# Causal attention with context copy and division behind the fourth key tile, and six instead of ten block stores on SyncE

## The diff under test

In the causal attention, ScalarE's context copy of the previous group (`take`) and VectorE's division of the group before that (`divide`) stood between the weights of the second and of the third key tile, and now stand behind those of the fourth. In the experts' pass SyncE stores the last 6 blocks instead of the last 10. GpSimd stores 67 instead of 63; the last four of these count on a semaphore of their own, `s_late`. GpSimd doesn't wait for them at the end of the pass; SyncE, ScalarE and GpSimd do in the attention, where they wait for `s_last`.

```diff
@@ pass_causal, ScalarE
             for n in range(NG * B):
                 weigh(n // NG, n % NG, 0)
                 weigh(n // NG, n % NG, 1)
+                weigh(n // NG, n % NG, 2)
+                weigh(n // NG, n % NG, 3)
                 if n >= 1:
                     take((n - 1) // NG, (n - 1) % NG)
-                weigh(n // NG, n % NG, 2)
-                weigh(n // NG, n % NG, 3)
@@ pass_causal, VectorE
                 weigh(n // NG, n % NG, 0)
                 weigh(n // NG, n % NG, 1)
+                weigh(n // NG, n % NG, 2)
+                weigh(n // NG, n % NG, 3)
                 if n >= 2:
                     divide((n - 2) // NG, (n - 2) % NG)
-                weigh(n // NG, n % NG, 2)
-                weigh(n // NG, n % NG, 3)
@@
-LAST_BLOCKS = 10
+LAST_BLOCKS, LATE_BLOCKS = 6, 4
@@ pass_experts, GpSimd
             for j in range(NSLOT - LAST):
                 row = pool.value_load(slot_row[0:1, j:j + 1], min_val=0, max_val=ROWS - P)
                 pool.wait_ge(s_y, j + 1)
-                nc.gpsimd.dma_start(io["sorted"][bass.ds(row, P), :], y[j % NY]).then_inc(s_yout[j % NY], 16)
+                nc.gpsimd.dma_start(io["sorted"][bass.ds(row, P), :], y[j % NY])\
+                    .then_inc(s_yout[j % NY] if j < NSLOT - NY else env.s_late, 16)
             for i in range(NY):
-                pool.wait_ge(s_yout[i], 16 * ((NSLOT - LAST - i + NY - 1) // NY))
+                pool.wait_ge(s_yout[i], 16 * ((NSLOT - NY - i + NY - 1) // NY))
@@ pass_attend, SyncE, ScalarE and GpSimd (each at its place)
             sp.wait_ge(env.s_last, 16 * LAST_BLOCKS)
+            sp.wait_ge(env.s_late, 16 * LATE_BLOCKS)
```

More of the change, by code:

```diff
@@ L2844, in _ @@
             act.wait_ge(env.s_last, 16 * LAST_BLOCKS)
+            act.wait_ge(env.s_late, 16 * LATE_BLOCKS)
             for x in slots():
@@ L2954, in _ @@
             pool.wait_ge(env.s_last, 16 * LAST_BLOCKS)
+            pool.wait_ge(env.s_late, 16 * LATE_BLOCKS)
             for x in slots():
@@ L3145, in build @@
         env.cs = env.early[1][:, env.heads.end:env.heads.end + (NT - 1) * GC].rearrange("p (n c) -> p n c", c=GC)
-        env.s_blank, env.s_blank_z, env.s_last = keep.sem("blank"), keep.sem("blank_z"), keep.sem("last")
+        env.s_blank, env.s_blank_z, env.s_last, env.s_late = (
+            keep.sem(n) for n in ("blank", "blank_z", "last", "late"))
         env.planes = env.x.rearrange("p n d -> p (n d)")[:, BLANK * D:BLANK * D + 5 * SEQ].rearrange("p (n t) -> p n t", n=5)
```

## What the kernel has to compute

```python
def _attention(x, wq, bq, wk, bk, wv, bv, wo, bo):          # first block
    ...
    scores = jnp.einsum('bhqd,bhkd->bhqk', q, k) / jnp.sqrt(jnp.float32(D))
    causal = jnp.tril(jnp.ones((s, s), jnp.float32))
    att = jax.nn.relu(scores) * causal
    att = att / (jnp.sum(att, axis=-1, keepdims=True) + 1e-09)
    ctx = jnp.einsum('bhqk,bhkd->bhqd', att, v)
    ...

def _L1_ffn_ref(x, W_qkv, b_qkv, W_gate, b_gate, W_experts, b_experts):   # last block
    ...
    attn = jax.nn.softmax(attn, axis=-1)
    attn_out = jnp.einsum('bhqk,bkhd->bqhd', attn, v).reshape(B, S, D)
    gate = jax.nn.softmax(x @ W_gate + b_gate, axis=-1)
    top_g, top_i = jax.lax.top_k(gate, TOP_K)
    combine = jnp.sum(jax.nn.one_hot(top_i, E, dtype=x.dtype) * top_g[..., None], axis=2)
    expert_out = jnp.einsum('bsd,edf->bsef', x, W_experts) + b_experts
    moe_out = jnp.einsum('bsef,bse->bsf', expert_out, combine)
    return attn_out + moe_out
```

## The kernel as it stood

| what | value |
|---|---|
| median of 3 runs | 2060.64 us (2057.02 to 2064.02) |
| profiled execution: its time, its span | 2060.01 us, 2058.2 us |
| TensorE matmul busy | 1869.3 us (91%) |
| VectorE busy | 1481.3 us (72%) |
| ScalarE busy | 940.9 us (46%) |
| GpSimd busy | 973.6 us (47%) |
| mean granted TensorE clock | 0.952 |

### One profiled run, no edit

One profiled execution on the slowest core, in us unless ns is written; L12 is line 12 of the kernel. 1 busy time (PEld: TensorE's weight loads), 2 busy tenths in 40 slices (PEclk: granted clock), 3 DMA queues, 4 the chain that ended last, 5 costly groups with the idle time before them and its releaser, 6 DMA issues. The chain is left out here.

```text
span 2058.2 us, 36255 instructions
## 1 busy us (share of the span) xinstructions
PE 1869.3 (91%) x10746; PEld 1188.1 (58%) x10746; DVE 1481.3 (72%) x4018; ACT 940.9 (46%) x2116; POOL 973.6 (47%) x1650
## 2 busy tenths in 40 slices
PE   7997997999799999799999688689797899999997
PEld 5886773444688888577776332588574233333332
DVE  3334896666477777699998488577666899988981
ACT  1112564555212212344443244355452477777777
POOL 3554564555333333233332121188545766666662
PEclk9997999999899999999999899699897799999999
DMA  4331668777100000695000200168766544443420
GB/s 135 115 116 35 159 168 208 150 151 146 47 1 1 1 1 1 264 414 219 1 1 1 64 11 11 39 176 206 197 210 161 95 97 99 104 93 91 94 69 27
DMA packets 241801, 215.00 MB, mean 104 GB/s; under 512 B 117210, under 2 KB 216316, under 8 KB 241500
## 3 DMA queue, kind: packets, MB, share of 16 engines
q1 hardware_dynamic: 232268, 187.35, 34.6%
q0 software_dynamic: 9360, 25.57, 3.8%
HBM read 108.04 MB, written 103.12 MB: 103 GB/s over the span
## 5 line engine op out<-in xcount | busy, mean ns | idle before, releaser
L2860 ACT ACTIVATE attend_w<-ps 128x512 f32<-128x512 f32 x512 | 281.8, 596 | 96.9 <-PE ps L2730 94.6
L3067 DVE TENSOR_REDUCE attend_mx<-ps 128x1 f32<-128x512 f32 x448 | 282.1, 681 | 37.8 <-PE ps L2714 36.6
L2714 PE MATMUL ps<-keep_x,keep_o 96*128 96x512 bf16 x512 | 203.8, 412 | 6.8 <-DVE attend_mx L3064 2.7
L2730 PE MATMUL ps<-keep_o,keep_x 99*128 99x512 bf16 x512 | 191.6, 384 | 8.1 <-DMA keep_o<-attend_nparts 5.4
L1009 DVE SCALAR_TENSOR_TENSOR keep_early<-ps,first_causal 128x512 f32<-128x512 f32 (+3 forms) x256 | 110.6, 483 | 64.3 <-PE ps L901 60.4
L2714 PEld LDWEIGHTS ps<-keep_x,keep_o 96*128 96x128 bf16 x512 | 48.7, 99 | 187.0 <-DVE attend_mx L3067 116.6
L987 POOL TENSOR_TENSOR keep_early<-keep_early,first_causal 128x128 f32<-128x128 f32 x256 | 111.9, 460 | 93.9 <-ACT keep_early L961 92.9
L1215 PE MATMUL ps<-mlp_zT,keep_early 128*128 128x128 f32 x1056 | 128.4, 280 | 8.0 <-ACT mlp_zT L1257 8.0
L2748 PE MATMUL ps<-attend_w,keep_early 128*17 128x512 f32 x1024 | 135.5, 598 | 0.0
L961 ACT ACTIVATE keep_early<-ps 128x512 f32<-128x512 f32 (+3 forms) x256 | 98.6, 440 | 76.4 <-PE ps L901 74.5
L1215 PEld LDWEIGHTS ps<-mlp_zT,keep_early 128*128 128x128 f32 x1056 | 122.1, 194 | 16.0 <-ACT mlp_zT L1257 16.0
(11 more groups left out here) (401 smaller groups left out, 4441.2 us busy)
## 6 DMA issues: line engine op xcount, KB each, us to landing
sorted<-keep_x SPq DMA_DIRECT2D x3, 14720.0 KB, 75.2
tok_xin<-in_xk SPq DMA_DIRECT2D x64, 256.0 KB, 2.6
qk_parts<-qkv_parts SPq DMA_DIRECT2D x33, 384.0 KB, 3.2
qk_parts<-moe_parts SPq DMA_DIRECT2D x32, 384.0 KB, 3.2
sorted<-moe_zn POOLq DMA_DIRECT2D x63, 128.0 KB, 2.6
keep_o<-qk_parts SPq DMA_DIRECT2D x16, 384.0 KB, 4.6
keep_x<-qk_parts SPq DMA_DIRECT2D x16, 384.0 KB, 5.9
moe_zs<-sorted SPq DMA_DIRECT2D x45, 128.0 KB, 2.5
```

What stands on the lines that cost most here:

```text
L2714: nc.tensor.matmul(ps[:, bank, :], qs[0:R, x.buf(0), h, t * P:(t + 1) * P], ks[0:R, x.buf(0), h, :], start=True, stop=True).then_inc(s_msc, 1)
L2730: nc.tensor.matmul(ps[:, SC + i % RING, :], ks[:, x.buf(2), HG * g + j, kt * P:(kt + 1) * P], qs[:, x.buf(2), HG * g + j, :], start=True, ...
L2860: nc.scalar.activation(w[:, j, kt % 2, :], ps[:, SC + (HG * k + j) % RING, :], ACT.Exp)\
L3067: nc.vector.tensor_reduce(mx[:, t, k:k + 1], ps[:, MX + (at + 1) % RING, :], AX, ALU.max)\
```

## Measured

Run time stayed within half a per cent, down by 0.36%.

The changed kernel takes 2051.93 us (median of 8 runs, 2050.21 to 2055.42), the kernel before, in 8 runs, 2059.91 us (2057.02 to 2064.02): 8.0 us less, a ratio of 0.9964 with a 95% interval of 0.9952 to 0.9975. The profiled execution of the changed kernel took 2050.21 us, its span is 2048.6 us (2058.2 before).

What follows compares the result with a forecast made beforehand. The prediction took TensorE's score-bank waits in the causal attention and SyncE's ten closing stores in the experts' pass as what decides the time: 2060.6 - 8.7 - 4.1 = 2047.8 us, range 2042 to 2054.

Steps and rivals of the forecast that it cites:

- one of its two terms: The forecast's two savings: 8.7 us in the causal attention and 4.1 us at the end of the experts' pass.
- The ring of five banks: Causal attention: third-tile weights no longer start behind the context copy, so TensorE waits less for score banks; 0.28 us a group, 8.7 us.
- The copy and the division, forecast to fall into idle time: Causal attention: moved behind the fourth tile, they (0.17 + 0.25 + 0.42 us) fall where both engines idled for 1.8 us.
- the pass ends with that queue: End of the experts' pass: SyncE's store queue sets the end; six stores instead of ten save 4.1 us.
- The forecast counted GpSimd as done with its last issue: End of the experts' pass: GpSimd issues four more stores until about 1568.7 us, so it ends before SyncE.
- The rival for a slower kernel: Attention: division delays next groups by some 0.2 us each, GpSimd's late stores cost several us; about 2068 us, slower 0.03.
- The forecast 12.8 us: Whole kernel: the forecast saving, 8.7 us from the causal attention and 4.1 us from the end of the experts' pass.

## Review

### Why the prediction was right in its direction and range, and wrong in one of its two terms

The main cause of the measured 8.0 us is one wait removed from the causal attention. TensorE stood 0.40 us in each head group, 12.3 us in 31 waits, until ScalarE had freed a score bank, since the context copy on ScalarE, and the division on VectorE beside it, stood ahead of the third key tile's weights. With the copy and the division behind the fourth tile that wait is gone, and a group takes 5.87 us instead of 6.18. With this half of the change alone the kernel took 2050.55 us, ratio 0.9957; with the stores' half alone 2058.1 us, ratio 0.9996.

Point by point:

- The ring of five banks, forecast to give 0.28 us a group and 8.7 us in all: the mechanism was right and a group's size a little low, 0.31 us. With no load in the way the two kernels' attention was 9.7 us apart (196.3 and 186.6 us). The forecast's words lay the wait on the copy alone. Its share and the division's aren't shown, as no run moves one without the other; in the kernel before, VectorE's weights of the third tile started at 423.17, even behind ScalarE's at 423.01, so the copy moved alone would probably have won little.
- The copy and the division, forecast to fall into idle time: right. ScalarE still had 1.32 us and VectorE 1.05 us idle ahead of the next group's scores.
- What was left out: that the attention also waits for loads, though the rows of the kernel before already had 0.7 us of such a wait. The second batch's first key stack lands near 351 us in both kernels, behind 2.5 MB of the next pass's weights. SyncE issues these ahead of the stacks (until 335.8 us in the changed kernel), and both share full DMA engines: the load of the values that SyncE issues right behind the stacks took 10.2 us to land, and 6.2 us with the weights moved behind all stacks. How much comes from the later issue and how much from the sharing isn't separated, as moving the weights removes both. The changed kernel came to it earlier and stood 2.09 us instead of 0.70; then TensorE's granted clock was 0.66 in the stage from 350 to 355 us (1.00 before), and that group took 7.46 us (from its first weights to the next group's) where the kernel before took 6.49. Against the usual 5.87 and 6.18 us that is 1.6 and 0.3 us more. So 1.4 us of longer waiting and 1.3 us of slower running went back: 9.6 - 2.7 leaves the 6.8 us measured, to a tenth. With the weights' load moved behind all stacks no such wait was left, and the attention of the kernels with and without the change was 9.7 us apart.
- The step that failed is "the pass ends with that queue", SyncE's, at the end of the experts' pass, worth 4.1 us in the sum. SyncE did get ready 4.6 us earlier against the last result. But GpSimd's program closes with a drain that took 6.69 us behind 63 stores and 7.01 us behind 67. It was hidden as long as SyncE issued ten stores, to 1575.6 us with the drain over at 1572.7. With four more stores on GpSimd the drain ended at 1568.0 us, 3.7 us behind SyncE, and the pass ended 1.4 us after it. The forecast counted GpSimd as done with its last issue. In the pair of traces this end gave 0.9 us, and with the stores' change alone 0.3 us were lost there. Neither is clear of scatter: from the last expert result to the next pass's first load it was 8.1, 7.0 and 7.9 us in three traces with ten stores on SyncE, and 7.2, 8.4, 7.1 and 8.7 us in four with six there and four more on GpSimd. So this half gave nothing that can be seen.
- That the drain is what holds the pass: with the four stores on ScalarE's queue instead, GpSimd's drain began at 1557.3 us and ended at 1564.0, ScalarE's queue was the last at 1564.5, and the next pass started 3.4 us behind the last result's end instead of 6.8.
- The rival for a slower kernel, the division in the way of the next group and late landings of GpSimd's four stores, didn't show: VectorE is idle for 1.05 us ahead of the next group's scores, and no wait on those landings is in the trace.

The forecast 12.8 us were 8.0. That the time, 2051.93 us, lies in the range of 2042 to 2054 us is in part luck: 2060.6 us less the 6.8 us that the attention gave makes 2053.8 us, just inside the upper end, and the rest lies in stretches that also scatter by 1 to 3 us between runs.

The Trainium skill, DMA: Bandwidth & Descriptors, section Issuing engines are not separate DMA queues, says that DMAs started by different engines interleave on the same 16 DMA engines, so that another issuer saves only issuing time. The runs agree as far as they go: moving four stores off SyncE took 3.8 us off its issues (10.20 to 6.39 us), and whether that shortened the pass depended on what else the new issuer had to close.

What stays open: what GpSimd's drain does in its 6.7 us. It isn't a wait for landings, as with 63 stores GpSimd waits for all their landings ahead of the drain and it takes 6.69 us all the same. Whether fewer DMAs on GpSimd would make it short was not run.

### What to carry to other kernels

When work is moved from one queue to another at the end of a pass, read every engine's closing records, not only its last instruction: the new end is the next slowest engine's, and GpSimd's closing drain behind DMAs of its own took 6.2 to 7.0 us here. When a ring of banks is the limit, put the consumer that frees a bank ahead of copies nobody waits for yet. And when a stretch gets faster, look at once for the fixed arrivals in it, since a load that landed just in time can take part of the gain back, here 1.4 us by the wait and 1.3 us by the slower running behind it, with the lower granted clock.

### What the runs showed of the hardware

- GpSimd's DRAIN at the end of a pass took 6686 ns in the experts' pass with 63 plain stores of its own and 66 indirect DMAs (in four traces, to the ns), 7012 ns with 67 plain stores (in four traces), and 6241 ns in the attention pass of the kernel before, where GpSimd issued 66 indirect DMAs alone. In the passes where GpSimd issued no DMA it took 41 to 1489 ns. Behind four stores more it is 326 ns longer; those four were also the only ones whose landings GpSimd hadn't waited for, so which of the two the 326 ns come from isn't shown, nor what sets the bulk.
- The attention pass's first load stands 1.4 us behind the end of the last engine's drain in all these traces, whichever engine was last: SyncE (1575.6 to 1577.03), GpSimd (1568.0 to 1569.46) or ScalarE (1564.5 to 1565.83).
- One wait of 2.09 us on TensorE, with 1.00 granted in the stages ahead of it, was followed by a stage of 0.66 (levels of 1.2 and 2.4 GHz); a wait of 3.45 us at the same place, with the attention's half alone, by 0.66 too, and one of 2.74 us, with four stores on ScalarE, by 0.57 and then 0.75. One of 2.26 us a batch later, with the weights moved, was followed by two stages of 0.83. The wait of 0.70 us in the kernel before was followed by 1.00.
